# New instruction orders on all engines of a four-layer quaternion-attention block, with written-out fill and drain, preloaded tables and one placed copy

## The diff under test

The order of the steps is new on every engine. The first slots and the last are no longer the slot's list with missing units left out, but lists of their own (`fill`, `drain`); the slot's list serves for k = -1 to 12. The single banks are given to other matmuls, with exceptions for some units. ScalarE loads the table of the next function by hand, ahead of the wait for its input. a0, which was copied to two banks of ps_c, is copied to one (bank 3), and two reads of VectorE take it from there. The copy of x_norm to x_stream by DMA is gone: the first layer's addition reads x_norm. In the last layer the addition of x and the gated branch is done before the mlp's result (`add_ahead`). The parameter rows are loaded in 8 transfers instead of 11, issued from ScalarE. Lists that follow the same pattern (fill and drain of the other engines, SyncE's) are left out below.

```diff
-AHEAD = 4
-BANKS = {"rot0": ("q", "fc3", "lg", "t2", "fc1",),
-         "rot1": ("t1", "v", "qd", "fc0",),
-         "spec": ("fc2", "kd", "spectrum",),
-         "out": ("proj", "st", "k", "ffn", "vd", "mlp",)}
+FIRST, LAST = -1, SLOTS - 4
+BANKS = {"rot0": ("v", "qd", "fc2", "proj",),
+         "rot1": ("t1", "q", "st", "mlp", "spectrum",),
+         "spec": ("k", "vd", "fc3", "ffn",),
+         "out": ("kd", "t2", "fc0", "fc1", "lg",)}
+OTHER_BANKS = {("conv", 0): "spec",
+               ("conv", 1): "out",
+               ("conv", 2): "rot1",
+               ("conv", 3): "out",
+               ("fc1", 15): "rot0",
+               ("fc3", 14): "rot1",
+               ("ffn", 14): "rot0",
+               ("ffn", 15): "rot1",
+               ("lin", 0): "spec",
+               ("mlp", 14): "spec",
+               ("mlp", 15): "out",
+               ("params", 0): "rot1",
+               ("proj", 15): "rot1",
+               ("rproj", 0): "rot0",
+               ("spectrum", 15): "rot0"}
...
-        def run_slots(first, second, slot):
+        def run(fill, slot, drain):
             done = {}
-            for k in range(-AHEAD, SLOTS):
-                def at(lag, step, *args):
-                    for unit in range(done.get((step, args), 0), min(k + lag, SLOTS - 1) + 1):
-                        step(Turn(unit), *args)
-                        done[step, args] = unit + 1
-                order = {-AHEAD: first, 1 - AHEAD: second}.get(k, slot)
-                order(at)
-            assert all(units == SLOTS for units in done.values())
+            def do(unit, step, *args):
+                assert done.get((step, args), unit) == unit
+                step(Turn(unit), *args)
+                done[step, args] = unit + 1
+            fill(do)
+            for k in range(FIRST, LAST + 1):
+                slot(lambda lag, step, *args: 0 <= k + lag < SLOTS and do(k + lag, step, *args))
+            drain(do)
+            assert all(units == B or units >= SLOTS - B for units in done.values())
...
-                for b in range(B):
-                    sp.wait_ge(s["x0_ready"], b + 1)
-                    sp.dma_start(x_stream[:, T * b:T * b + T], x_norm[:, T * b:T * b + T]).then_inc(s["x0_copied"], 16)
...
             def slot(at):
-                at(1, projection)
-                at(3, t1)
                 at(0, fc, 2)
-                at(0, sparse_t)
-                at(3, qkv, 2)
+                at(0, fc, 1)
                 at(3, qkv, 1)
                 at(3, qkv, 0)
-                at(0, full_product)
-                at(0, sparse_product)
+                at(2, scores)
+                at(3, qkv, 2)
+                at(2, c0_base)
+                at(0, sparse_t)
+                at(0, fc, 3)
                 at(3, qkv_diff, 1)
-                at(0, fc, 3)
+                at(0, mlp)
+                at(3, qkv_diff, 0)
                 at(3, qkv_diff, 2)
-                at(2, c0_base)
-                at(2, scores)
-                at(3, qkv_diff, 0)
-                at(0, mlp)
                 at(1, t2)
                 at(2, spectrum)
+                at(0, full_product)
                 at(1, fc, 0)
-                at(1, fc, 1)
+                at(2, projection)
+                at(0, sparse_product)
+                at(4, t1)
...
+            table = []
+            def use_table(func):
+                if table != [func]:
+                    act.preload_act_table(func)
+                    table[:] = [func]
...
             def cosine(n):
+                use_table(ACT.Sin)
...
-            def place_factors(n):
-                for j in ("q_sb", "qd_sb"):
-                    act.wait_ge(s[j], n.through())
-                if n.k:
-                    act.wait_ge(s["tripled"], n.through(1))
-                act.activation(ps_c[:, 2:4], quat[:, n.par, 0, 0:1].broadcast_to((P, 2, S)), ACT.Copy)
-                act.activation(ps_c[:, 1], quat[:, n.par, 1, 0], ACT.Copy).then_inc(s["placed"], 1)
+            def place_a0(n):
+                act.wait_ge(s["q_sb"], n.through())
+                act.wait_ge(*((s["tripled"], n.through(1)) if n.k else (s["xt_sb"], B)))
+                act.activation(ps_c[:, 3], quat[:, n.par, 0, 0], ACT.Copy).then_inc(s["placed0"], 1)
+            def place_a1(n):
+                act.wait_ge(s["qd_sb"], n.through())
+                act.wait_ge(*((s["tripled"], n.through(1)) if n.k else (s["xt_sb"], B)))
+                act.activation(ps_c[:, 1], quat[:, n.par, 1, 0], ACT.Copy).then_inc(s["placed1"], 1)
...
             def gelu(n, k):
+                use_table(ACT.Gelu)
...
             def exponentials(i):
+                use_table(ACT.Exp)
...
+            def slot(at):
+                at(3, place_a1)
                 at(4, normalise, 1)
-                at(4, sort_columns)
-                at(4, h1_empty)
-                at(4, qkv_empty, 2)
-                at(4, qkv_empty, 1)
-                at(4, qkv_empty, 0)
-                at(4, count_turns)
...
-            def slot(at):
-                at(0, gelu, 3)
-                at(3, diff_empty, 2)
-                at(1, normalise, 2)
-                at(3, cosine)
-                at(2, scores_empty)
-                at(3, diff_empty, 0)
-                at(1, exponentials)
-                at(3, place_factors)
-                at(1, h2_empty)
                 at(1, gelu, 0)
-                at(4, normalise, 1)
-                at(2, negate_max)
-                at(1, gelu, 1)
                 at(4, sort_columns)
                 at(4, h1_empty)
                 at(4, ffn_gate)
-                at(1, sparse_empty)
+                at(1, gelu, 1)
                 at(1, gelu, 2)
-                at(4, qkv_empty, 2)
                 at(4, qkv_empty, 1)
                 at(4, qkv_empty, 0)
+                at(3, scores_empty)
+                at(4, qkv_empty, 2)
                 at(4, count_turns)
+                at(1, sparse_empty)
+                at(2, negate_max)
+                at(1, gelu, 3)
                 at(4, diff_empty, 1)
+                at(4, cosine)
+                at(2, normalise, 2)
+                at(4, place_a0)
+                at(4, diff_empty, 0)
+                at(2, h2_empty)
+                at(4, diff_empty, 2)
+                at(2, exponentials)
...
-                tt(ps_c[:, 2:4], ps_c[:, 2:4], b[:, 2:4], ALU.mult).then_inc(s["c23a_r"], 1)
+                tt(ps_c[:, 2:4], ps_c[:, 3:4].broadcast_to((P, 2, S)), b[:, 2:4], ALU.mult).then_inc(s["c23a_r"], 1)
...
             def add_attention(n):
-                x = x_stream[:, n.tiles]
-                if n.k == 0:
-                    dve.wait_ge(s["x0_copied"], B * 16)
+                x = (x_norm if n.k < B else x_stream)[:, n.tiles]
                 dve.wait_ge(s["attn_ps"], n.through())
-                tt(x, by_tiles(room("proj", n)), x, ALU.add).then_inc(s["x_mid"], 1)
+                tt(x_stream[:, n.tiles], by_tiles(room("proj", n)), x, ALU.add).then_inc(s["x_mid"], 1)
             def stats_2(n):
                 dve.wait_ge(s["x_mid"], n.through())
                 layer_stats(n, 2, n.through())
+            def add_ahead(n):
+                if n.layer == LAYERS - 1:
+                    dve.wait_ge(s["x_mid"], n.through())
+                    dve.wait_ge(s["acc_made"], T * n.b + T)
+                    tt(x_in[:, n.tiles], x_stream[:, n.tiles], x_in[:, n.tiles], ALU.add).then_inc(s["ahead_r"], 1)
             def add_mlp(n):
-                x = x_stream[:, n.tiles]
+                x, summed = x_stream[:, n.tiles], x_stream[:, n.tiles]
+                if n.layer == LAYERS - 1:
+                    x, summed = x_in[:, n.tiles], result[:, n.par]
+                    dve.wait_ge(s["ahead_r"], n.b + 1)
+                    if n.b >= 2:
+                        dve.wait_ge(s[f"out{n.par}_out"], 16)
                 dve.wait_ge(s["mlp_ps"], n.through())
-                tt(x, by_tiles(room("mlp", n)), x, ALU.add).then_inc(s["x_ready"], 1)
+                tt(summed, by_tiles(room("mlp", n)), x, ALU.add).then_inc(s["x_ready"], 1)
...
-            def finish(n):
-                if n.layer == LAYERS - 1:
-                    dve.wait_ge(s["x_ready"], n.through())
-                    dve.wait_ge(s["acc_made"], T * n.b + T)
-                    if n.b >= 2:
-                        dve.wait_ge(s[f"out{n.par}_out"], 16)
-                    tt(result[:, n.par], x_stream[:, n.tiles], x_in[:, n.tiles], ALU.add).then_inc(s["resulted"], 1)
...
+            def fill(do):
+                do(0, start_stats)
+                do(1, start_stats)
+                do(0, start_norm)
+                do(0, start_stats_1)
+                do(2, start_stats)
+                do(1, start_norm)
+                do(3, start_stats)
+                conv_weights()
+                do(1, start_stats_1)
+                do(2, start_norm)
+                bias_high()
+                do(2, start_stats_1)
+                bias_remainder()
```

(327 more changed lines are left out.)

304 lines of the change are left out of this document (137 added, 167 removed).

## What the kernel has to compute

```python
# x: (4 batches, 512 positions, 128 features), float32
xn = layernorm(x)
h = xn
for i in range(4):                                  # layers
    q, k, v = split(layernorm(h, ln1) @ aw + ab)    # 16 heads of 8
    quat = lambda y: stack(y, diff along positions, roll by one head, cos(y))
    p = hamilton(hamilton(quat(q), quat(k)), quat(v))     # 4x4 quaternion products
    a = ifftn(fftn(p) * filter).real[..., 0] * (1 + 0.1 * modulation)
    h = h + a @ pw + pb
    h = h + gelu(layernorm(h, ln2) @ fw + fb) @ mw + mb
# beside it, once, on xn: two gates (grouped conv, batch norm, gelu, linear, softmax),
# of each row the 32 largest scores kept:
ffn = (xn @ W) * kept(score_out) + (xn * kept(score_in)) @ W + bias
out = x + h + ffn
```

## Baseline

| | |
|---|---|
| time, median of 3 runs | 434.07 us (433.3 to 434.76) |
| the profiled execution's own time | 434.04 us |
| its span | 431.9 us |
| granted TensorE clock, mean of the span | 0.972 |
| TensorE matmul busy | 357.4 us (83%) |
| VectorE busy | 375.9 us (87%) |
| ScalarE busy | 344.8 us (80%) |
| GpSimd busy | 332.1 us (77%) |
| DMA queues, share of 16 engines | 16.1% for the main queue |

### Profiler output for the unedited kernel

How to read it: one execution, slowest core, us unless ns; L and a number is a source line. 1 busy time by engine, 2 the same in 40 slices (tenths; PEclk the granted TensorE clock), 3 DMA queues, 4 the chain that set the end, 5 groups by cost and what they waited for, 6 DMA issues and landing times.

```text
span 431.9 us, 6237 instructions
## 1 busy us (share of the span) xinstructions
PE 357.4 (83%) x1468; PEld 203.6 (47%) x1468; DVE 375.9 (87%) x1051; ACT 344.8 (80%) x579; POOL 332.1 (77%) x340
## 2 busy tenths in 40 slices
PE   0565766699898979898998989897989898997885
PEld 0231332346463736454464646463636455465454
DVE  7945695889999998999998999899999989999751
ACT  1458759789898989898989899898989898986371
POOL 3857697966979998897989798979889887996010
PEclk9968889699999999999999999999999999999999
DMA  4255112001020203020201103020202020110000
GB/s 137 75 156 193 47 28 60 15 24 49 3 74 0 75 1 99 0 74 1 60 14 38 38 10 90 0 74 0 74 3 73 1 74 1 52 47 0 26 24 24
DMA packets 15684, 19.80 MB, mean 46 GB/s; under 512 B 2551, under 2 KB 7836, under 8 KB 15650
## 3 DMA queue, kind: packets, MB, share of 16 engines
q1 hardware_dynamic: 15650, 19.43, 16.1%
HBM read 4.74 MB, written 1.05 MB: 13 GB/s over the span
## 4 chain that ended last, share of the span: by engine, by line
PE 33%; ACT 28%; issue 12%; DVE 6%; POOL 1%; ACTq 1%; DMA 0%; SPq 0%; DVEq 0%; POOLq 0%
ACT normed L587 8%; PE ps_rot L425 7%; PE ps_rot L407 6%; ACT quat L643 4%; ACT L694 4%; ACT h L558 3%; PE ps_out L407 3%; ACT ps_c L651 3%; PE ps_out L414 2%; PE ps_spec L414 2%; PE ps_spec L444 2%; PE ps_spec L425 2%; PE ps_out L457 2%; ACT expd L694 2%; PE ps_rot L358 2%
## 5 line engine op out<-in xcount | busy, mean ns | idle before, releaser
L457 PEld LDWEIGHTS ps_out<-w_mlp,hidden 128*128 128x128 f32 x512 | 59.7, 192 | 4.8 <-issue 4.3
L457 PE MATMUL ps_out<-w_mlp,hidden 128*128 128x128 f32 x512 | 59.7, 275 | 0.0
L358 PE MATMUL ps_rot<-const,normed 128*128 128x128 f32 x128 | 21.4, 293 | 41.2 <-ACT normed L587 35.4
L425 PE MATMUL ps_rot<-h,w_fc 128*128 128x512 f32 x96 | 47.9, 607 | 5.5 <-ACT h L558 5.3
L587 ACT ACTIVATE normed<-x_stream,shift,rstd 128x128 f32<-128x128 f32 x112 | 45.8, 482 | 0.1
L444 PE MATMUL ps_spec<-triple,neg_hartley 128*128 128x512 f32 x96 | 45.7, 613 | 0.0
L1166 POOL TENSOR_TENSOR cross_a<-quat 128x1024 f32<-128x1024 f32 x16 | 43.7, 2728 | 0.0
L407 PE MATMUL ps_rot<-h,w_qkv 128*128 128x512 f32 x64 | 35.8, 642 | 5.5 <-ACT h L558 4.8
L1092 POOL TENSOR_TENSOR rstd<-var_eps,minus_half 128x4 f32<-128x4 f32 x36 | 37.2, 1033 | 2.8
L558 ACT ACT_TABLE_LOAD x16 | 20.5, 1283 | 22.9 <-PE ps_rot L425 22.8
L558 ACT ACTIVATE hidden<-ps_rot,par_all 128x512 f32<-128x512 f32 x48 | 32.6, 682 | 7.7 <-PE ps_rot L425 6.7
(11 more groups left out here) (147 smaller groups left out, 1042.2 us busy)
## 6 DMA issues: line engine op xcount, KB each, us to landing
quat<-quat SPq DMA_DIRECT2D x48, 240.0 KB
x_in<-in_L_attn_x_dram SPq DMA_DIRECT2D x4, 256.0 KB, 4.3
w_fc<-in_L_attn_fc_w_dram SPq DMA_DIRECT2D x4, 256.0 KB, 3.2
x_stream<-x_norm SPq DMA_DIRECT2D x4, 256.0 KB, 4.0
out_dram<-result SPq DMA_DIRECT2D x4, 256.0 KB, 2.3
w_qkv_raw<-in_L_attn_attn_w_dram SPq DMA_DIRECT2D x1, 768.0 KB, 4.7
quat<-quat SPq DMA_DIRECT2D x48, 16.0 KB
const<-shape_constants_dram SPq DMA_DIRECT2D x1, 400.0 KB, 3.5
```

Source lines behind the costliest of these rows:

```text
L358: last = pe.transpose(dst[:, i * P:(i + 1) * P], src[:, i], ident)
L425: pe.matmul(bank(name, n), w_fc[:, n.layer % 2, k * P:(k + 1) * P], h2[:, :], start=True, stop=True).then_inc(s[name + "_ps"], 1)
L457: last = pe.matmul(room[:, i * E:(i + 1) * E], lhs(k, i), w, start=False, stop=(k == len(pieces) - 1), skip_group_check=True)
```

## Forecast, written ahead of the run

The prediction took four nearly full engines, VectorE most of all, to bound the steady slots. It summed 434 - 10 (slots) - 7 (fill) - 3 (last batch) = 414 us, range 401 to 430.

## On the chip

New time over old: 0.9325, so faster.

The kernel after takes 405.3 us (median of 4 runs, 404.65 to 406.03) against 433.7 us before: a ratio of 0.9325, with a 95% interval of 0.930 to 0.935, so 28 us less. The profiled execution's span fell from 431.9 to 403.0 us, by 28.9.

The account below looks back on a forecast made before the run.

Parts of the forecast that it names:

- the three parts of the sum: Whole kernel: 10 us from the steady slots, 7 us from the fill, 3 us from the last 32 us.
- VectorE most of all: Steady slots: all four compute engines nearly full, VectorE the most, busy 95.3 us of 100.
- It lies on ScalarE, which has slack: Table load of 1.283 us, behind a matmul wait, can run inside it; ScalarE idles about 2.5 us a slot.
- what pays in this change is order: Whole change: little work is removed, one a0 copy and one late addition; the gain comes from order.
- The waits behind GpSimd: Steady slots: surpluses up to 1.0 us in frac and 0.8 in the sum are waits on shared memory.
- VectorE's idle and surplus time: Steady slots: half of it is won, put at 0.8 us a slot over 13 slots, 10 us.
- The fill, 7 us expected: From 20 to 60 us: interleaved steps and a dropped DMA round trip win back half of VectorE's 15 idle us.
- The drain, about 3 us expected: Last 32 us: an order that lets the last batch go ahead gives about 3 us.
- The strongest way to slower: Steady slots: fixed orders add 1 us mutual waiting each, 13 us; only the fill's 7 won, 440 us; slower 0.09.

## Review

### Why the prediction was right, and where a step of it failed

The direction was right, and the total came near: 414 us in a range of 401 to 430, against 405.3 measured. That was in part luck: two of the three parts of the sum were wrong, and their errors have opposite signs.

**The main cause of the gain is the new order of the steady slots, with the banks that go with it.** Between the first and the last triple, the one large product that each of the 16 units has, the kernel needs 316.5 us instead of 344.9; a slot went from 23.2 to 21.4 us. With everything of the change but the two small parts, so with the tables loaded automatically and a0 copied twice as before, the kernel took 405.55 us: the whole gain. No run separates the order from the banks. Two limits stood close together in the old orders, and the new ones lower both. The first was a loop between ScalarE and TensorE at 23.2 us a slot. With only the table loads written ahead and a0 copied once, the old orders took 424.3 us instead of 434.6, and a slot 22.47 us. There the second limit stood: VectorE, busy 98.7 us of 100, with 2.47 us for frac (its instruction on 128x1536 elements ahead of the cosine) and 1.53 us for a sum of two products, both lengthened by waits for GpSimd. The new order starts frac where GpSimd has only an instruction on 128x4 elements to delay, and frac takes 1.75 us: 0.72 us less a slot. The sum falls to about 1.34 in the steady slots, 0.19 less. Together that is 0.91 of the 1.1 us between 22.47 and 21.37. This division is read from the traces; no run moved frac alone. A shorter VectorE by itself would not have done it: with the two small parts and, besides, the sum cut to 0.69 us by leaving one product in PSUM (a term of the result left out), the old orders still took 22.03 us a slot, and VectorE waited up to 1.2 us for a product of GpSimd that its own frac had held up (2.79 us instead of 1.27).

**"VectorE most of all" as the bound of the steady slots: this step failed.** The prediction read it from the highest busy share, 95.3 us of 100, and took the whole gain of a slot out of VectorE's own time. When in the kernel before the sum of two products was cut from 1.52 to 0.69 us by keeping one of them in PSUM, a term of the result left out, the time stayed at 435.2 us against 434.6 and VectorE only idled longer. Its 1.1 us of idle time a slot was the sign: in each of nine slots it waited for TensorE's result, up to 1.1 us, and the chain of waits from 214 to 239 us went through ScalarE and TensorE alone. The same edit in the new kernel won 7 us. There it relieved two engines at once: VectorE's sum by 0.65 us a slot, and GpSimd, which fell from 97.65 us of 100, without a listed wait, to 91.22. In the run of the new orders without the two small parts VectorE was busy 20.74 us in one slot and 21.15 in another, GpSimd 20.90 in both, and both slots lasted 21.37. So in the new orders VectorE alone does not set the slot; it and GpSimd do together, by what each holds up of the other.

**"It lies on ScalarE, which has slack", of the table load: the outcome came, the reason failed.** ScalarE was busy 89 us of 100, but what it idled was time in which it waited for TensorE's answers inside the loop that set the slot. The load behind the wait for the fc matmul, and the second copy of a0, were on that loop: without them 10.3 us went in the old orders. In the new orders they cost nothing that can be measured (405.55 against 405.3 us), so that what pays in this change is order, as predicted. The Trainium skill, ScalarE: Activation LUTs, section "What ACT_TABLE_LOAD costs", gives about 1283 ns for a load and 2.66 us for a whole switch of tables with a drain; the trace agrees with the first (1283 ns), but a load that begins 0.02 us after an activation has ended (215.77) is followed by the next activation 1.29 us later (217.06), and for the whole switch the measurement decides.

**The waits behind GpSimd: the mechanism was right, and the size of the steady gain too small.** The prediction took the difference between two fracs of 1.75 and 2.78 us for such a wait, and the timelines of both engines show it: one begins where the other ends, and whoever comes second is recorded as busy the longer. But it halved VectorE's idle and surplus time on no evidence, and 0.8 us is not even that half: 1.1 us idle with surpluses of up to 1.0 and 0.8 make 2.9, and half of it is 1.45. It took 0.8 us a slot over 13 slots, 10 us. Measured were 1.83 us a slot, and 28.4 us over the 15 intervals between the first triple and the last. Of the 1.83, the first 0.73 lie above VectorE's limit, in the loop of ScalarE and TensorE, which the prediction does not name.

**The fill, 7 us expected: this failed outright.** The first triple came at 56.8 us instead of 55.0. Idle time in the fill was taken for time that interleaving would win back, without asking which wait ends last. The new list put the normalisation of the last batch behind a frac that waits 6.3 us, and then it collided with GpSimd's products and took 4.84 us instead of 1.10; TensorE waited 6.8 us for it. With that step moved ahead of the frac, the first triple comes at 52.6 us and the kernel takes 400.0 us. That is about 2.5 us earlier than in the kernel before, so even then the fill does not give the 7.

**The drain, about 3 us expected, was right:** from the last triple to the end it fell from 32.0 to 29.7 us. Which of the changes to the last slots gave this was not tested.

The two misses offset each other: 9 us too many in the fill (7 expected, 1.8 lost), 18 too few in the slots, which leaves the 9 us between 414 and 405.3.

The strongest way to slower, that the fixed orders would add 1 us of mutual waiting to a slot, did not come: ahead of VectorE's instructions no wait for another engine is listed between 120 and 330 us of the new kernel. What mutual waiting is left counts as busy time: about 0.65 us a slot in the sum behind GpSimd, and in GpSimd 1.62 us behind frac.

### What to carry to other kernels

The engine with the highest busy share need not be the bound: one that idles 1 us a slot for another's result is paced by that result, and the chain of waits over a whole slot says by which loop. An engine that lists no wait need not be the bound either, where the wait is hidden in its busy time. Several engines at 90% are several limits close together, so a fix for one alone pays until the next: here the two small parts paid 0.73 us a slot, and the new orders, which lowered both limits, 1.83. Where VectorE and GpSimd both read SBUF, the on-chip memory outside PSUM, look at the durations of the same instruction from slot to slot. In this kernel it paid to start the long frac beside a short GpSimd instruction (1.75 us instead of 2.47), and the sum that read one of its products from PSUM took 0.69 us in the steady slots, with no wait to be seen.

### What the runs showed of the hardware that was not expected

A VectorE instruction on 64x1 elements, 0.15 us when GpSimd is idle, took 1.14 and 1.19 us in the new fill while GpSimd multiplied:

```profile
52.24 0.14 DVE L964 TENSOR_TENSOR bn_sc<-bott,bn_sc 64x1 f32<-64x1 f32 x1
52.42 1.14 DVE L966 TENSOR_TENSOR bn_sc<-bn_mv,bn_sc 64x1 f32<-64x1 f32 x1
53.59 1.19 DVE L968 TENSOR_TENSOR bn_sc<-bott,bn_sc 64x1 f32<-64x1 f32 x1
```

The second and the third end where a GpSimd product of 1.26 us ends (at 53.54 and 54.77 us). In these rows the wait goes by the other engine's instruction, not by one's own size: a chain of three tiny steps paid twice for one of GpSimd's products. The other way round, GpSimd's product of 128x4 elements went from 0.20 to 1.82 us behind VectorE's instruction on 128x1536 elements, which took 1.75.
